# Attention probabilities of an early-fusion block: score tiles of 32 queries by 4 heads, turned by VectorE, with rotary partners moved by DMA

## The chip, the core and the metric

One core of a Trainium2 chip runs the whole kernel. Its engines work in order, each from its own queue, and wait for each other on semaphores: PE (TensorE, matrix products, with PEld for the loading of its weights), DVE (VectorE), ACT (ScalarE), POOL (GpSimd) and SP (SyncE, which issues DMAs). The metric is the device time of one execution in microseconds (us), as the median of several.

## The reference

32 images of 196 patches each are embedded and joined with 77 text rows: 273 tokens of 128 features. Attention with 8 heads of 16 features mixes the heads before and behind the softmax; a top-2 mixture of 8 experts follows.

```python
h = concatenate([patches @ w_tok.T + b_tok, txt], axis=1)          # 273 x 128
q, k, v = heads(layernorm(h) @ w_qkv.T + b_qkv)                    # 8 heads of 16
logits = einsum('bhid,bhjd->bhij', rope2d(q), rope2d(k)) * d**-0.5
attn = softmax(einsum('bhij,gh->bgij', logits, w_pre))
attn = einsum('bhij,gh->bgij', attn, w_post)
h = h + merge(attn @ v) @ w_out.T + b_out
h = h + layer_norm(x + top2_experts(x), out_g, out_b), with x = layernorm(h)
```

## The kernel before

All is in fp32. A first part does the images one after the other (a hardware loop over pairs of images, with the first and last images written out); a second part runs 76 tiles of 256 routed rows through the experts; a third adds and normalizes. This change rewrites the first part alone.

The mixing weights `w_pre` are put on the queries, so that one matrix product of 128 features gives the mixed scores of a head; `w_post` is put on the values. An image takes nine *slots*, u = 0 to 8, and each engine's `step` is a list of what it does in each slot. Slots 1 to 8 each do one head for the first 256 queries (`MQ`), as two tiles of 128 queries by 273 keys; slot 0 does the 17 queries that are left, for 4 heads to a tile of 68 rows. In a slot:

- PE computes two tiles of scores (`scores`) into one of two pairs of PSUM banks, and may do so once the exponentials of two slots ago have read that pair;
- DVE takes the row maxima (`head_max`, L934), ACT the exponentials with their row sums (`exps`, L686);
- a slot later DVE inverts the sums (`row_sums`, L913); DVE scales one tile (`head_probs`, L919) and ACT the other (`scaled`, L699);
- two slots after that PE turns four 128 x 128 blocks through an identity product (`probs_T`, L1243), ACT copies them to SBUF (`probsT`, L713), and PE multiplies them with the values (`weighted`, L1263). The last 17 keys have a path of their own (`rest_keys`, `own_keys`, `rest_T`, `weighted_rest`).

Between these stand the embedding and projections of the image ahead (`tok`, `xn_T`, `qk`, `vproj`; `token_stats`, `normed`, `rope_mul`, `values`) and the residual, norm and routing of images behind (`residual`, `norm2`, `normed2`, `xhat`, `gate`, `top`, `experts`, `rank`, `places`, `shares`, `place`, `scatter`). The rotary embedding projects q and k twice, once with the features of each rotary pair exchanged, and adds the two products.

## Time and profile before

| what | us |
|---|---|
| median of 3 runs (1420.57 to 1422.17) | 1421.75 |
| the profiled execution | 1420.51 |
| its span, first to last instruction | 1418.4 |
| busy in the span: PE, PEld | 1295.6, 1078.6 |
| busy in the span: DVE, ACT, POOL | 904.4, 1026.0, 852.1 |

The span is one execution as the profiler took it; the time also holds what lies around it. The shares of busy time are means over the three parts, which have different limits, so that the attention has to be read by itself.

### The profile page before, as it was taken

The page shows a single profiled execution, that of the slowest core. Times are in us where ns is not written, and L with a number is a line of the kernel's source. Part 1 is how long each engine was busy: PE and PEld are TensorE (multiplying, and loading weights), DVE is VectorE, ACT ScalarE, POOL GpSimd, SP SyncE. Part 2 cuts the span into 40 slices and gives each one's busy share as a digit, 9 for nine tenths or more (in the row PEclk, how much of TensorE's full clock was granted, in tenths as well). Part 3 has the DMA queues.
Part 4 walks back from the last instruction along what each step waited for, and adds up shares of the span by engine and source line. Part 5 has one row for each costly group of instructions (what it writes and reads, how often), then busy time and mean ns, then how long its engine had stood idle before and what let it go on. Part 6 is the DMA issues. An engine that isn't in the chain of part 4 may idle for free.

```text
span 1418.4 us, 34325 instructions
## 1 busy us (share of the span) xinstructions
PE 1295.6 (91%) x8234; PEld 1078.6 (76%) x8235; DVE 904.4 (64%) x3163; ACT 1026.0 (72%) x3008; POOL 852.1 (60%) x1873
## 2 busy tenths in 40 slices
PE   5899999999999999999999999999589999997774
PEld 4677787777788777788777778777589999996321
DVE  3766666776666776666776666775356666664665
ACT  2788887888887888887888887888145555553776
POOL 1126666556666556665556665566846666665676
PEclk9999999999999999999999999999689999998998
DMA  6001111111111011111111111100222222221664
GB/s 255 19 28 32 34 53 37 31 35 31 33 52 36 31 35 31 37 48 36 31 35 31 38 47 36 31 19 14 67 74 80 79 79 82 78 79 56 190 183 112
DMA packets 69187, 82.89 MB, mean 58 GB/s; under 512 B 11204, under 2 KB 59327, under 8 KB 68626
## 3 DMA queue, kind: packets, MB, share of 16 engines
q1 hardware_dynamic: 57264, 57.17, 13.7%
q0 software_dynamic: 11008, 19.06, 4.2%
q10 hardware_dynamic: 866, 6.12, 1.1%
q8 instruction: 18, 0.29, 0.1%
q14 instruction: 31, 0.25, 0.1%
HBM read 52.64 MB, written 30.64 MB: 59 GB/s over the span
## 4 chain that ended last, share of the span: by engine, by line
PE 54%; DVE 18%; POOL 9%; issue 9%; ACT 6%; DMA 1%; DVEq 1%; POOLq 0%; ACTq 0%; SPq 0%
PE PS L1263 10%; PE PS L1415 9%; PE PS L1225 8%; PE PS L1179 6%; PE PS L1243 4%; DVE bst L856 4%; DVE nmax L934 3%; PE PS L1402 3%; PE PS L1403 3%; PE PS L1404 3%; ACT E L686 2%; PE PS L1269 2%; POOL rs L452 2%; DVE xn L881 2%; POOL qT L475 2%
## 5 line engine op out<-in xcount | busy, mean ns | idle before, releaser
L1225 PE MATMUL PS<-kT,qs 128*128 128x273 f32 x1024 | 280.9, 397 | 1.8 <-ACT E L686 1.4
L1263 PE MATMUL PS<-AT,VP 128*128 128x273 f32 x1024 | 278.5, 394 | 0.0
L686 ACT ACTIVATE E<-PS,nmax 128x273 f32<-128x273 f32 x512 | 243.9, 484 | 25.8 <-DVE nmax L934 21.3
L934 DVE TENSOR_REDUCE nmax<-PS 128x2 f32<-128x546 f32 (+1 forms) x288 | 206.8, 718 | 72.2 <-PE PS L1225 72.2
L571 POOL DMA_INDIRECT dram_routed<-xr,slu x192 | 188.9, 984 | 60.6 <-issue 60.6
L1225 PEld LDWEIGHTS PS<-kT,qs 128*128 128x128 f32 x1024 | 184.2, 190 | 35.7 <-issue 2.9
L627 POOL DMA_INDIRECT dram_results<-arena,du x152 | 156.4, 1029 | 64.8 <-issue 64.2
L713 ACT COPY AT<-PS 128x512 f32<-128x512 f32 x256 | 150.2, 587 | 59.0 <-PE PS L1243 59.0
L1263 PEld LDWEIGHTS PS<-AT,VP 128*128 128x128 f32 x1024 | 175.3, 191 | 20.2
L1243 PEld LDWEIGHTS PS<-small,E 128*128 128x128 f32 x1024 | 125.9, 141 | 52.8 <-ACT ATR L720 22.2
L1243 PE MATMUL PS<-small,E 128*128 128x128 f32 x1024 | 156.2, 274 | 8.9 <-ACT ATR L720 8.7
L1415 PE MATMUL PS<-w2s,VP 128*128 x1216 | 147.7, 275 | 0.0
L913 DVE RECIPROCAL rsum<-esum 128x2 f32<-128x2 f32 (+1 forms) x288 | 45.4, 158 | 160.2 <-ACT E L686 143.2
L669 ACT ACTIVATE qs<-qT,small 128x256 f32<-128x256 f32 x256 | 128.4, 502 | 24.3 <-POOL qT L475 24.3
L816 ACT ACTIVATE VP<-PS,b1f 128x256 f32<-128x256 f32 x304 | 119.2, 474 | 33.5 <-PE PS L1404 33.5
L1415 PEld LDWEIGHTS PS<-w2s,VP 128*128 128x128 f32 x1216 | 142.1, 192 | 0.0
L699 ACT ACTIVATE E<-E,rsum 128x256 f32<-128x256 f32 x256 | 132.7, 518 | 9.5 <-DVE rsum L913 5.8
L491 POOL TENSOR_TENSOR EK<-E,rsum 128x34 f32<-128x34 f32 x256 | 63.1, 252 | 90.7 <-DVE rsum L913 88.9
L919 DVE TENSOR_SCALAR E<-E,rsum 128x256 f32<-128x256 f32 x256 | 101.7, 397 | 9.0
L1179 PE MATMUL PS<-wtok,arena 128*98 128x128 f32 x768 | 98.4, 280 | 8.9 <-DMA arena<-in_x 8.9
L807 ACT CAST rounded<-PS 128x256 fp32r<-128x256 f32 x76 | 28.3, 372 | 105.2 <-PE PS L1390 105.2
L686 ACT ACTIVATION_READ_ACCUMULATOR E<-PS,nmax 128x1 f32 x512 | 102.6, 200 | 0.0
(181 smaller groups left out, 2741.0 us busy)
## 6 DMA issues: line engine op xcount, KB each, us to landing
arena<-in_x SPq DMA_DIRECT2D x32, 588.0 KB, 3.7
arena<-dram_routed SPq DMA_DIRECT2D x76, 144.0 KB, 2.4
dram_h<-H SPq DMA_DIRECT2D x32, 147.0 KB
w1hl<-dram_h SPq DMA_DIRECT2D x32, 147.0 KB
stage<-dram_results SPq DMA_DIRECT2D x16, 196.0 KB
AT<-dram_results SPq DMA_DIRECT2D x16, 196.0 KB
out<-VP SPq DMA_DIRECT2D x32, 98.0 KB
dram_routed<-xr,slu POOLq DMA_INDIRECT x192, 2.3
```

Source lines behind the costliest of these rows:

```text
L571: g_.indirect_dma_start(out=routed, out_offset=bass.IndirectOffsetOnAxis(ap=slu[0:rows, par, k, t:t + 1], axis=0), in_=xr[0:rows, par, t, ...
L627: g_.indirect_dma_start(out=results.rearrange("n (k d) -> (n k) d", k=2), out_offset=bass.IndirectOffsetOnAxis(ap=du[:, u, h, :], axis=0), ...
L669: nc.scalar.activation(qs[:, g % QR, :], qT[:, par, 0:MQ], ACT.Copy, scale=wpre[:, g:g + 1]).then_inc(S["q_scaled"], 1)
L686: nc.scalar.activation(bank, PS[0:rows, 2 * ((par + u) % 2) + t, 0:N], ACT.Exp, bias=nmax[0:rows, u, t:t + 1], accum_out=esum[0:rows, u, t ...
L699: last = nc.scalar.activation(own_tile, own_tile, ACT.Copy, scale=rsum[:, u, 1:2])
L713: nc.scalar.copy(AT[:, u - 1, :, 0:MQ], PS[:, TB, :].rearrange("p (c q) -> p c q", c=FULL)).then_inc(S["probsT_sb"], 1)
L934: v.tensor_reduce(nmax[0:rows, u], PS[0:rows, b0:b0 + 2, 0:N], AX.X, ALU.max, negate=True).then_inc(S["max"], 1)
L1179: last = mm(PS[0:R, MA, t * D:(t + 1) * D], xt[:, p, q, t * R:(t + 1) * R], wtok[:, q, :], start=(q == 0), stop=(q == QP - 1))
L1225: last = mm(PS[0:rows, 2 * ((par + u) % 2) + t, 0:N], q, kT[:, par, 0:N], start=True, stop=True)
L1243: last = tr(PS[:, TB, at:at + 128], E[:, (u - 1) % EB, t, keys], idn[:])
L1263: last = mm(acc, VP[:, par, g, c, :], AT[:, g, c, :], start=(g == 0 and c == 0), stop=False)
L1415: last = mm(o, GT[:, u % 2, c, h * 128:(h + 1) * 128], w2s[:, bass.ds(e * FH + c * D, D)], start=(c == 0), stop=(c == FC - 1))
```

## The change

A score tile is now 32 queries by 4 heads: 128 rows, in which a block of 32 rows is one head. The 273 queries are padded to nine blocks of 32, with two groups of 4 heads, which makes 18 tiles in nine equal slots; the path of the last 17 queries and keys is gone. ACT writes the scaled queries in that layout (`q_scale`) and repeats the normalized tokens four times (`normedT`, 1152 columns), so that `vproj`, now in nine products, gives the values in it too, in three steps of `values`. ACT scales both tiles of a slot (`scaled`), in front of the exponentials of the next. DVE turns both in one instruction of 576 columns, in blocks of 32 x 32 (`turn`), straight into SBUF (`turned`). PE multiplies them with the values one tile at a time, in the second half of the image's step and in the next (`weighted`). The features are reordered so that a rotary pair lies 64 partitions apart: q and k are projected once, the sine products go to the partner's partitions by two DMAs each (`swap`), and POOL adds. The lags of the other work change, and the loop has three more steps (-2 to 34) around its 32 images. (Lines with + and - as in the diff, in parts.)

```diff
-FULL = N // 128
-RT = N - FULL * 128
-NR = 2
-HR = NH // NR
-RM = HR * RT
-MQ = FULL * 128
-NU = NH + 1
-NW = N + N % 2
-AC = NU + NR
+KB = 32
+NB = -(-N // KB)
+NPAD = NB * KB
+HR = 128 // KB
+NG = NH // HR
+NU = NG * NB // 2
+NW = 2 * NB
+NQ = NG * NPAD
+EB = 3
...
+        turned = sb("turned", [128, 2 * half])
+        TA = turned[:].rearrange("p (u g b n) -> p u g b n", u=2, g=NG, b=NB)
+        swapped = sb("swapped", [D, 2, NPAD])
+        qT = sb("qT", [D, NPAD])
+        qs = sb("qs", [D, NG, NB, HR, KB])
+        VP = sb("VP", [128, 2, NG, NB, D])
+        E = sb("E", [128, EB, 2, NPAD])
...
+            def swap(j, n):
+
+                sp.wait_ge(S["sin_k" if n else "sin_q"], j + 1)
+                for h in range(2):
+                    to, of = slice(h * D // 2, (h + 1) * D // 2), slice((1 - h) * D // 2, (2 - h) * D // 2)
+                    sp.dma_start(swapped[to, n, :], rsn[of, n, :]).then_inc(S["swap_k" if n else "swap_q"], 16)
+
+            def step(i, par):
...
+            def rope_add_q(b):
+                pool.wait_ge(S["rope_q"], b + 1)
+                pool.wait_ge(S["swap_q"], 32 * b + 32)
...
+                    if u == 1 and here(i - 3):
+                        shares(i - 3)
+                        both_masks(i - 3)
+                        routed_columns(i - 3, 1 - par)
+                    if u == 2 and here(i - 2):
+                        norm2(i - 2)
+                    if u == 2 and here(i):
+                        hb(i, par)
+                    if u == 3 and here(i + 1):
+                        rope_add_q(i + 1)
+                    if u == 3 and here(i - 2):
+                        kept2(i - 2)
+                    if u == 4 and here(i - 3):
                         place(i - 3, 1 - par)
+                    if u == 5 and here(i + 1):
+                        rope_add_k(i + 1, 1 - par)
+                    if u == 5 and here(i - 3):
                         scatter(i - 3, 1 - par, 0)
+                    if u == 7 and here(i + 2):
+                        norm1(i + 2)
+                    if u == 8 and here(i - 3):
                         scatter(i - 3, 1 - par, 1)
...
+            def q_scale(i, g):
+
+                act.wait_ge(S["q_sb"], i + 1)
                 if below(i, 1) and g == 0:
                     act.wait_ge(S["setup_gpsimd"], 5)
-                if g >= QR:
-                    act.wait_ge(S["scores_ps"], NU * i + g - QR + 2)
-                elif not below(i, 1):
-                    act.wait_ge(S["scores_ps"], NU * (i - 1) + g + NH - QR + 2)
-                nc.scalar.activation(qs[:, g % QR, :], qT[:, par, 0:MQ], ACT.Copy, scale=wpre[:, g:g + 1]
+                if not below(i, 1):
+                    act.wait_ge(S["scores_ps"], NU * (i - 1) + (NU // 2 + 1 if g < HR else NU))
+                nc.scalar.activation(qs[:, g // HR, :, g % HR, :], qT[:].rearrange("p (b n) -> p b n", b=NB), ACT.Copy, scale=wpre[:, g:g + 1]
                                      ).then_inc(S["q_scaled"], 1)
 
             def exps(i, par, u):
...
-                if u == 0:
-                    if below(i, 1):
-                        act.wait_ge(S["setup_gpsimd"], 4)
-                    else:
-                        act.wait_ge(S["probsT_ps"], turn_no(i - 1, 0) + 1)
-                        act.wait_ge(S["own"], i)
-                elif u > EB or not below(i, 1):
-                    old = (i, u - EB) if u > EB else (i - 1, u - EB + NH)
-                    act.wait_ge(S["probsT_ps"], turn_no(*old) + 1)
-                    act.wait_ge(S["rest"], NH * old[0] + old[1])
+                if below(i, 1) and u < EB:
+                    act.wait_ge(S["setup_gpsimd"], 4)
+                else:
+                    act.wait_ge(S["probsT"], NU * i + u - EB + 1)
                 for t in range(2):
-                    rows, bank = (RM, ER[:, t, 0:N]) if u == 0 else (128, E[:, (u - 1) % EB, t, 0:N])
-                    nc.scalar.activation(bank, PS[0:rows, 2 * ((par + u) % 2) + t, 0:N], ACT.Exp,
-                                         bias=nmax[0:rows, u, t:t + 1], accum_out=esum[0:rows, u, t:t + 1]
+                    nc.scalar.activation(E[:, u % EB, t, 0:N], PS[:, 2 * ((par + u) % 2) + t, 0:N], ACT.Exp,
+                                         bias=nmax[:, u, t:t + 1], accum_out=esum[:, u, t:t + 1]
                                          ).then_inc(S["exp"], 1)
 
             def scaled(i, u):
 
                 act.wait_ge(S["recip"], NU * i + u + 1)
-                if u == 0:
-                    for t in range(2):
-                        last = nc.scalar.activation(ER[:, t, 0:N], ER[:, t, 0:N], ACT.Copy,
-                                                    scale=rsum[0:RM, 0, t:t + 1])
-                else:
-                    own_tile = E[:, (u - 1) % EB, 1, 0:MQ]
-                    last = nc.scalar.activation(own_tile, own_tile, ACT.Copy, scale=rsum[:, u, 1:2])
-                last.then_inc(S["probs_act"], 1)
-
-            def probsT(i, u):
-                act.wait_ge(S["probsT_ps"], turn_no(i, u) + 1)
-                if u == 0:
-                    if not below(i, 1):
-                        act.wait_ge(S["av_ps"], NH * i)
-                    nc.scalar.copy(AT[:, :, :, MQ:N].rearrange("p g c q -> p c g q"),
-                                   PS[:, TB, 0:FULL * NH * RT].rearrange("p (c g q) -> p c g q", c=FULL, g=NH)
-                                   ).then_inc(S["probsT_sb"], 1)
-                else:
-                    if not below(i, 1):
-                        act.wait_ge(S["av_ps"], NH * (i - 1) + u)
-                    nc.scalar.copy(AT[:, u - 1, :, 0:MQ], PS[:, TB, :].rearrange("p (c q) -> p c q", c=FULL)
-                                   ).then_inc(S["probsT_sb"], 1)
-
-            def restT(i, r):
-                act.wait_ge(S["probsT_ps"], rest_no(i, r) + 1)
-                if not below(i, 1):
-                    act.wait_ge(S["av_rest"], NR * (i - 1) + r + 1)
-                nc.scalar.copy(ATR[:, r, :], PS[0:RM, TB, 0:N]).then_inc(S["probsT_sb"], 1)
+                for t in range(2):
+                    rows = E[:, u % EB, t, 0:N]
+                    last = nc.scalar.activation(rows, rows, ACT.Copy, scale=rsum[:, u, t:t + 1])
+                last.then_inc(S["probs"], 1)
...
-                    head = behind(i, u, 3, has)
-                    if u == 3 and has["res"]:
+                    if u == 7 and here(i - 1):
                         attn_out(i - 1)
-                    if head and u != 3:
-                        probsT(*head)
-                    before = behind(i, u, 1, has)
-                    if before:
-                        scaled(*before)
-                    lead = ahead_of(i, u, 3, has)
-                    if lead and lead[1] > 0:
-                        q_hi(lead[0], par if u + 3 < NU else 1 - par, lead[1] - 1)
-                    if head and u == 3:
-                        probsT(*head)
-                    if has["attn"]:
+                    j, before = done_before(i, u, 1)
+                    if here(j):
+                        scaled(j, before)
+                    if u < HR and here(i):
+                        q_scale(i, HR + u)
+                    if u >= NU - HR and here(i + 1):
+                        q_scale(i + 1, u - (NU - HR))
+                    if here(i):
                         exps(i, par, u)
-                    if head and head[1] in (HR, NH):
-                        restT(head[0], head[1] // HR - 1)
-                    if u == 0 and has["rout"]:
+                    if u == 1 and here(i + 1):
+                        normedT(i + 1)
+                    if u == 1 and here(i - 3):
+                        gap_exp(i - 3)
+                    if u == 3 and here(i - 2):
+                        normed2(i - 2)
+                    if u == 4 and here(i - 2):
                         xhat(i - 2, par)
-                    if u == 1 and has["rout"]:
+                    if u == 6 and here(i - 2):
                         x2_T(i - 2)
-                    if u == 5 and has["rout"]:
-                        act.wait_ge(S["logit_gap"], i - 1)
-                        nc.scalar.activation(ed[:], dl[:], ACT.Exp).then_inc(S["gap_exp"], 1)
-                    if u == 5 and has["emb"]:
-                        normedT(i + 1)
-                    if u == 7 and has["res"]:
-                        normed2(i - 1)
-            steps(act, step)
...
+            def turn(i, par, u):
+
+                dve.wait_ge(S["probs"], NU * i + u + 1)
                 if not below(i, 2):
+                    dve.wait_ge(S["av_ps"], NU * (i - 1))
+                if 2 * u + 1 == NB:
+                    to = TA[:, par, :, :, NPAD - KB:NPAD]
+                else:
+                    g, t = (0, 2 * u) if 2 * u < NB else (1, 2 * u - NB - 1)
+                    to = TA[:, par, g, :, t * KB:(t + 2) * KB].rearrange("p b (t n) -> p t b n", t=2)
+                v.transpose(to, E[:, u % EB]).then_inc(S["probsT"], 1)
 
...
+                    j, before = done_before(i, u, 1)
+                    if here(j):
+                        row_sums(j, before)
+                    if here(i):
+                        row_max(i, par, u)
+                    j, before = done_before(i, u, 2)
+                    if here(j):
+                        turn(j, par if u >= 2 else 1 - par, before)
+                    if u == 0 and here(i - 3):
+                        top(i - 3)
+                        experts(i - 3)
+                    if u == 1 and here(i - 2):
+                        residual(i - 2, par)
+                    if u == 2 and here(i + 1):
+                        rope_mul(i + 1, 0)
+                    if u == 2 and here(i):
+                        values(i, par, 2)
+                    if u == 3 and here(i - 3):
+                        places(i - 3)
+                    if u in (3, 5) and below(i, 1) and i == 0:
+                        first_weights(u // 4)
+                    if u == 6 and below(i, 1) and i == 0:
+                        dve.wait_ge(S["b1_ps"], 1)
+                        v.tensor_tensor(b1f[:], PS[:, ACC, 0:NE * FC], b1c[:], ALU.add).then_inc(S["b1_kept"], 1)
+                    if u == 4 and here(i + 1):
+                        rope_mul(i + 1, 1)
+                    if u == 6 and here(i + 1):
                         values(i + 1, 1 - par, 0)
+                    if u == 7 and here(i + 2):
+                        token_stats(i + 2, par)
+                    if u == 8 and here(i + 2):
+                        normed(i + 2, par)
+                    if u == 8 and here(i + 1):
+                        values(i + 1, 1 - par, 1)
+                    if u == 8 and here(i - 2):
+                        logits(i - 2)
...
+                    if u >= 7 and here(i):
+                        weighted(i, par, u - 7)
+                    if u < 7 and here(i - 1):
+                        weighted(i - 1, 1 - par, u + 2)
+                    if u in (1, 2, 3, 4) and below(i, 1) and i == 0:
+                        shifted_bias(u - 1)
+                    if u == 1 and here(i):
+                        vproj(i, 2)
+                    if u == 1 and here(i + 1):
+                        xn_T(i + 1)
+                    if u == 1 and here(i - 2):
+                        proj(i - 2)
+                    if u == 2 and here(i + 1):
+                        queries(i + 1)
+                    if u == 3 and here(i - 3):
+                        rank(i - 3)
+                    if u == 4 and here(i + 1):
+                        keys(i + 1)
+                    if u in (4, 5, 6) and here(i + 2):
+                        tok(i + 2, par, u - 4)
+                    if u == 6 and here(i + 1):
+                        vproj(i + 1, 0)
+                    if u == 6 and here(i - 2):
+                        x2T_(i - 2, par)
+                    if u == 8 and here(i + 1):
+                        vproj(i + 1, 1)
+                    if u == 8 and here(i - 2):
                         gate(i - 2)
```

ACT in the kernel before, slots 6 and 7 of one image (L713 copies a turned block, L699 scales, L669 scales queries, L686 are the exponentials):

```order
L713 COPY AT<-PS 128x2x256
L699 ACTIVATE E<-E,rsum 128x256
L686 ACTIVATE E,esum<-PS,nmax 128x273 x2
L713 COPY AT<-PS 128x2x256
L699 ACTIVATE E<-E,rsum 128x256
L669 ACTIVATE qs<-qT,small 128x256
L686 ACTIVATE E,esum<-PS,nmax 128x273 x2
L720 COPY ATR<-PS 68x273
```

And after the change, from slot 3 to the beginning of slot 5 (L644 scales, L625 scales queries, L635 are the exponentials, L675 and L685 the norm of the image behind):

```order
L644 ACTIVATE E<-E,rsum 128x273 x2
L625 ACTIVATE qs<-qT,small 128x9x32
L635 ACTIVATE E,esum<-PS,nmax 128x273 x2
L675 ACTIVATE y<-H,nr 98x128 x3
L644 ACTIVATE E<-E,rsum 128x273 x2
L635 ACTIVATE E,esum<-PS,nmax 128x273 x2
L685 ACTIVATE xr<-y,rr 98x128 x3
L644 ACTIVATE E<-E,rsum 128x273 x2
```

The copies of turned blocks are gone, the scaling is of two tiles, and every scaling waits for sums of the exponentials right before it on this engine.

DVE in the kernel before, slots 7 and 8, each with its inversion, scaling and maximum, and the work on the image ahead:

```order
L913 RECIPROCAL rsum<-esum 128x2
L919 TENSOR_SCALAR E<-E,rsum 128x256
L934 TENSOR_REDUCE nmax<-PS 128x2
L891 SCALAR_TENSOR_TENSOR rc<-PS,small,cosT 128x294
L891 SCALAR_TENSOR_TENSOR rsn<-PS,small,cosT 128x294
L913 RECIPROCAL rsum<-esum 128x2
L919 TENSOR_SCALAR E<-E,rsum 128x256
L934 TENSOR_REDUCE nmax<-PS 128x2
L901 TENSOR_TENSOR VP<-PS,small 128x1024
```

And after, slots 2 and 3:

```order
L827 RECIPROCAL rsum<-esum 128x2
L832 TENSOR_REDUCE nmax<-PS 128x2
L844 STREAM_TRANSPOSE turned<-E 128x2x9x32
L810 SCALAR_TENSOR_TENSOR rsn<-PS,small,cosT 128x288
L812 SCALAR_TENSOR_TENSOR rc<-PS,small,cosT 128x288
L820 TENSOR_TENSOR VP<-PS,small 128x2x384
L827 RECIPROCAL rsum<-esum 128x2
L832 TENSOR_REDUCE nmax<-PS 128x2
L844 STREAM_TRANSPOSE turned<-E 128x2x9x32
```

The scaling of 256 columns has left DVE, and a transpose of 576 columns stands behind each maximum.

DVE after the change, from the values of image 0 to the first maximum:

```order
L820 TENSOR_TENSOR VP<-PS,small 128x2x384
L788 TENSOR_TENSOR H<-PS,small 98x256
L774 BN_STATS bst<-H 98x6
L774 BN_STATS bst<-H 98x6 x2
L777 COPY hold<-bst 98x1
L779 BN_AGGR mv<-bst 98x2 x3
L799 TENSOR_SCALAR xn<-H,mv,rs 98x128
L799 TENSOR_SCALAR xn<-H,mv,rs 98x128 x2
L820 TENSOR_TENSOR VP<-PS,small 128x2x384
L832 TENSOR_REDUCE nmax<-PS 128x2
```

The statistics and norm of image 1 and a second part of the values now come before the first maximum of image 0; before, they came behind it.

## Rows read from the trace of the kernel before

**Rows 1.** Windows: length; busy PE, PEld, DVE, ACT, POOL (instructions); PEclk; DMA share; GB/s.
```profile
500.00:530.00 30.00, 28.88 (x178) 23.74 (x177) 20.10 (x72) 24.55 (x76) 18.44 (x47) 1.00 0.12 36
1330.00:1360.00 30.00, 20.76 (x59) 8.50 (x57) 19.51 (x93) 23.19 (x59) 22.70 (x50) 1.00 0.65 187
```

**Rows 2.** Groups by line: instruction, shapes, count, busy us, mean ns, idle before.
```profile
L1243 PE MATMUL PS<-small,E 128*128 128x128 f32 x1024 | 156.2, 274 | 8.9 <-ACT ATR L720 8.7 <-ACT AT L707 0.2
L713 ACT COPY AT<-PS 128x512 f32<-128x512 f32 x256 | 150.2, 587 | 59.0 <-PE PS L1243 59.0
...
L1109 DVE CAST rounded<-w1hl 128x1024 fp32r x76 | 52.7, 694 | 1.8 <-issue 1.0 <-PE PS L1404 0.3
```

**Rows 3.** Chain of waits, first exponentials: start us, length us, what.
```profile
28.29 1.05 ACT ER L686 x4
```

**Rows 4.** ScalarE's timeline, the last exponentials: start us, length us, line, operation.
```profile
990.05 0.21 ACT L686 ACTIVATION_READ_ACCUMULATOR E<-PS,nmax 128x1 f32 x1
```

**Rows 5.** Chain of waits, the first tile of the expert part.
```profile
1034.85 0.69 PE PS L1390 x2
```

**Rows 6.** VectorE's timeline, one image's round: start us, length us, line, operation, count.
```profile
512.34 0.16 DVE L913 RECIPROCAL rsum<-esum 68x2 f32<-68x2 f32 x1 [0.36 <-ACT ER L686]
...
521.56 0.73 DVE L934 TENSOR_REDUCE nmax<-PS 128x2 f32<-128x546 f32 x1 [2.36 <-PE PS L1225]
522.21 0.41 DVE L870 TENSOR_TENSOR H<-PS,small 98x256 f32<-98x256 f32 x1
...
523.79 0.16 DVE L913 RECIPROCAL rsum<-esum 128x2 f32<-128x2 f32 x1
...
525.13 0.86 DVE L881 TENSOR_SCALAR xn<-H,mv,rs 98x128 f32<-98x128 f32 x3
525.90 0.15 DVE L956 COPY hold<-gl 98x1 f32<-98x1 f32 x1
...
526.79 0.14 DVE L913 RECIPROCAL rsum<-esum 128x2 f32<-128x2 f32 x1
...
527.97 0.54 DVE L943 TENSOR_TENSOR H<-PS,HB 98x384 f32<-98x384 f32 x1
...
529.55 0.13 DVE L913 RECIPROCAL rsum<-esum 128x2 f32<-128x2 f32 x1
...
530.66 0.53 DVE L891 SCALAR_TENSOR_TENSOR rc<-PS,small,cosT 128x294 f32<-128x294 f32 x1
...
531.53 0.18 DVE L970 CAST ixf<-ix 98x6 f32<-98x6 uint32 x1
...
532.12 0.16 DVE L913 RECIPROCAL rsum<-esum 128x2 f32<-128x2 f32 x1
```

**Rows 7.** ScalarE's timeline, slots of one image, same columns.
```profile
505.33 1.27 ACT L750 ACTIVATE y<-H,nr 98x128 f32<-98x128 f32 x3
...
511.28 0.47 ACT L686 ACTIVATE ER<-PS,nmax 68x273 f32<-68x273 f32 x1
...
512.11 0.20 ACT L686 ACTIVATION_READ_ACCUMULATOR ER<-PS,nmax 68x1 f32 x1
512.20 0.98 ACT L760 ACTIVATE xr<-y,rr 98x128 f32<-98x128 f32 x3
...
513.54 0.94 ACT L695 ACTIVATE ER<-ER,rsum 68x273 f32<-68x273 f32 x2
514.38 0.51 ACT L669 ACTIVATE qs<-qT,small 128x256 f32<-128x256 f32 x1
514.78 0.48 ACT L686 ACTIVATE E<-PS,nmax 128x273 f32<-128x273 f32 x1
...
522.40 0.49 ACT L686 ACTIVATE E<-PS,nmax 128x273 f32<-128x273 f32 x1
```

**Rows 8.** GpSimd's timeline, second norm to routed columns, behind the attention.
```profile
1000.29 0.21 POOL L501 TENSOR_TENSOR tv<-mv,epsT 98x3 f32<-98x3 f32 x1
...
1006.44 0.29 POOL L545 TENSOR_SCALAR tokb<-tokb 98x24 f32<-98x24 f32 x1
```

More of the change, by code:

```diff
@@ L1375, in _, with shifted_bias @@
[L1375 to L1377 removed]
+            pe.wait_ge(S["bv_cols"], 1)
+            mm(PS[0:R, MB, 0:D], bvs[:, 1:2].broadcast_to([D, R]), wout, start=True, stop=True).then_inc(S["bv_ps"], 1)
+            def shifted_bias(part):
+                if part == 0:
+                    pe.wait_ge(S["w1_loaded"], 32)
+                w1_ = stage.rearrange("p a n -> p (a n)")
+                each = NE * FC // 4
+                for n in range(part * each, (part + 1) * each):
+                    last = mm(PS[:, ACC, n:n + 1], w1_[:, n * 128:(n + 1) * 128], lnb[:, 0:1], start=True, stop=True)
+                if part == 3:
+                    last.then_inc(S["b1_ps"], 1)
```

565 lines of the change are left out of this document (179 added, 386 removed).

## The prediction

> **What bounds the kernel now.** I read the busy time of the engines over one image in the middle of the loop first [rows 1]: in 30.0 us PE is busy 28.88, ACT 24.55, DVE 20.10, POOL 18.44, at a granted clock of 1.00. The attention part is PE's, and ACT and DVE have 5 and 10 us to spare per image. Then the groups by line [rows 2]: PE's four transposes of a slot alone are 156.2 us, 4.88 per image. Then the ends of the part: the first exponentials start at 28.29 [rows 3], the last end at 990.05 + 0.21 = 990.26 [rows 4], so 32 images take 961.97, 30.06 each. The first expert tile is turned at 1034.85 [rows 5], 44.6 later, and the remaining 383.55 of the 1418.4 span is not touched by the change.
>
> **PE.** The transposes go (4.88 per image). Of the rest I count columns: removed are 272 and 512 of the transposes for the last queries and keys, 34 of their folding, 546 of their products with the values and 588 of the second projections, 1952 in all; added are two products with the values (546) and six of the value projection (768), 1314. So PE needs at most 28.88 - 4.88 = 24.0 per image. It stops being the bound if DVE and ACT, which take over its work, need more than that.
>
> **DVE, slot by slot.** Everything here but the transpose is a row. Each slot has an inversion, at most 0.16, and a maximum of 0.65 (521.56 to 522.21) [rows 6]. The transpose is not in the trace. The nearest row is the maximum, which also streams a tile pair once: 546 columns in 0.65, so 576 in 0.69. Below it lies the fastest fp32 copy, 1024 columns in 0.694 [rows 2], which makes 0.39; above it two passes at the maximum's rate, 1.38. I take 0.69, because a maximum is one element in per step as a transpose is, and keep both ends. The Trainium skill's Vector Engine (DVE) Microarchitecture Reference, section 3.8 (The reshape front-end and per-opcode configuration), says that the transposing front end sustains one element per cycle and lane, and its VectorE: DVE Perf Modes gives 0.96 GHz: as an estimate 0.60 plus a fixed part, and by that the sum would be about the one below; no run here shows it yet. A slot's base on DVE is then 0.16 + 0.65 + 0.69 = 1.50. On it lie, by their rows [rows 6]:
> - slot 0: the top-2 choice 0.89 (525.90 to 526.79) and the masks 0.59 (531.53 to 532.12): 2.98
> - slot 1: the residual and its statistics, 1.58 (527.97 to 529.55): 3.08
> - slot 2: two rotary products 0.87 (530.66 to 531.53) and 768 columns of values, 0.91 at the maximum's rate: 3.28
> - slot 3: two tiny additions: under 2
> - slot 4: two rotary products: 2.37
> - slot 5: nothing: 1.50
> - slot 6: values: 2.41
> - slot 7: token statistics and the copy of the logits, 1.58 (522.21 to 523.79): 3.08
> - slot 8: the norm, 0.77 (525.13 to 525.90), and values: 3.18
>
> **ACT, slot by slot.** Its order makes a ring with DVE: exponentials, inversion, scaling, exponentials of the next slot. From the end of the row sums 0.03 pass to the inversion (512.11 + 0.20 to 512.34 [rows 6, 7]), 0.16 in it, 0.11 from a DVE result to ACT (521.56 + 0.73 to 522.40), 0.84 for two scalings (513.54 to 514.38), 0.45 for the scaled queries (0.40 for 256 columns, 514.38 to 514.78, now 288) and 1.03 for the exponentials (511.28 to 512.31) [rows 7]: 2.62. The maximum of the next slot is done 0.81 after the inversion began and hides under the scalings. Where ACT has other work behind the exponentials, that fills the 0.30 of the ring, and only the excess counts; instructions overlap by 0.10 (513.54 + 0.94 against 514.38). Slot 4 has the norm of slot 3 in front, 1.27, and no queries: -0.11 + 1.17 + 0.84 + 1.03 = 2.93. Slot 5 has the second scaling of that norm, 0.98: -0.11 + 0.88 + 0.84 + 0.45 + 1.03 = 3.09. The 1152 columns of repeated tokens behind slot 1 are at most 2.25 x 0.587 [rows 2] = 1.32, and start 0.46 before DVE ends slot 1: 3.17 into slot 2, under DVE's 3.28.
>
> **The sum.** A slot lasts as long as the longer of the two, since the inversion opens it on DVE and waits for ACT. Slots 0, 1, 2, 7, 8 are DVE's: 2.98 + 3.08 + 3.28 + 3.08 + 3.18 = 15.60. Slots 3 to 6 are ACT's: 2.62 + 2.93 + 3.09 + 2.62 = 11.26. Together 26.86; PE runs a slot ahead and has 24.0 of work in it. I take 27.0 for what such a sum leaves out (PE's own rows leave 1.12 of 30 unexplained [rows 1]; here the waits between the two engines are already in it). 32 x 27.0 = 864, against 961.97.
>
> At the start, image 1's statistics (1.58), the wait for its reciprocal root, its norm (0.77) and a second part of the values (0.91) now stand on DVE in front of the first maximum, and the swap of partners by DMA stands in front of the first queries: I take 5, an estimate from these rows, with nothing there to hide it. At the end, POOL is the chain as before, but one image's shares, masks and second norm more come behind the last exponentials: 1000.29 to 1006.73, 6.4 [rows 8]. In the loop the DMA swaps cost nothing: the sine product of q is made in slot 2 and its sum is needed in slot 5. Without that cover each microsecond would cost 32.
>
> Sum: 28.3 + 5 + 864 + 44.6 + 6.4 + 383.55 = 1331.9 of span; the profiled execution lies 2.1 above its span, so **1334**. The median of the runs shown is 1.2 above that execution, which I leave out.
>
> **Rivals.**
> - *Two passes in the transpose* (1.38; the other side). The five DVE slots grow by 0.69 each, slot 6 by 0.48, the others by little: 31.0 per image, 128 us more, **1462**, slower. It decides at the length where 32 images take 961.97 - 11.4: 29.7 each. With 5d + (d - 0.21) = 2.7 that is d = 0.48, a transpose of 1.17. For it speaks that no row shows one in fp32; against it, that every DVE row over 500 columns runs near one column per step or faster [rows 2, 6].
> - *POOL late for ACT.* From the gap's exponential behind slot 1 to the root that the last scaling of the norm in slot 4 waits for, POOL does its small operations, 6.44 [rows 8], and two additions of a whole tile, with about 8.2 of time between. ACT is in order, so scalings and exponentials are queued behind it, and DVE behind those. At 1.5 per image: 28.5, **1382**. POOL's 18.44 of 30 busy speaks against a general lack.
> - *A transpose of 0.39.* Slots 0, 1, 7, 8 lose 0.30, slot 2, then ACT's, 0.13: **1291**.
> - *PE loses its clock.* PE now has about 3 us of gaps in 27. In the last part PE is busy 20.76 of 30 and the clock is still 1.00 [rows 1], which speaks against it. At the lower of the two levels PE's 24.0 would be 48: **2006**. The Trainium skill's TensorE: Matmul & The Clock Gate, Part 1 (The HAM clock gate), has throttled as the default state and activity as what releases it; by that rule fewer transposes and more gaps could bring this on, and the row of the last part does not bear it out.
> - *No gain:* the change removes the work that bounds PE, so the time staying within 0.2% (about what a measurement can tell from no change) needs a mean transpose close to 1.17.
>
> **Chances.** The forecast (1305 to 1360) 0.67; POOL late (1360 to 1410) 0.12; two passes 0.13; the short transpose 0.03; PE's clock 0.02; near no change 0.03. The range that holds eight in ten reaches from the short transpose to a transpose a little under the deciding length: 1290 to 1425. The likeliest alone is 1305 to 1360. Faster: 0.67 + 0.12 + 0.03 + a little of the case around the deciding length = 0.83; same 0.03; slower 0.14.
>
> **What would show it.** Right: image after image 27 us apart; DVE busy near 24 of them and ACT near 24, PE near 23 at clock 1.00; the transposes 0.7 to 0.8 each; in slots 0, 1, 2, 7 and 8 ACT idle until a maximum or an inversion, in slots 3 to 6 DVE idle until the exponentials. Wrong: transposes over 1.1; ACT's second scaling of the norm idle until POOL; DVE idle until PE's scores; PE's clock under 1.

## The result and the profile after

The changed kernel takes **1350.11 us** (median of 4 runs, 1348.05 to 1357.80) against 1421.96 of the kernel before on the same chip: ratio 0.9505, 95% interval 0.9466 to 0.9544. The forecast was 1334 with a range of 1290 to 1425. The profiled execution took 1348.94 with a span of 1347.0, so the mean of the other runs lies a little above the one that is read here.

Parts 1 and 2 of the page of the changed kernel (busy time, share and instructions of each engine; granted clock in 40 slices):

```profile
PE 1165.0 (86%) x7082; PEld 984.4 (73%) x7083; DVE 985.2 (73%) x3131; ACT 999.3 (74%) x2880; POOL 782.7 (58%) x1585
PEclk8899999999999999999999999987699999998998
```

The forecast was a sum of four terms, so the windows are cut at its seams: the first exponentials (31.73), the ends of image 0 and of image 30, taken at the inversions of the next image's slot 0 (67.86, 890.55), the end of the last exponentials (910.99) and the first expert tile (962.58).

```profile
core 0: us, PE busy (x) PEld busy (x) DVE busy (x) ACT busy (x) POOL busy (x), PEclk, DMA share, GB/s
31.73:67.86 36.13, 31.89 (x176) 28.06 (x175) 27.00 (x49) 22.29 (x67) 4.39 (x5) 0.86 0.10 27
67.86:890.55 822.69, 748.61 (x4207) 625.74 (x4206) 682.57 (x2062) 719.75 (x2151) 476.40 (x1052) 1.00 0.17 48
890.55:911.00 20.45, 17.70 (x85) 14.26 (x84) 14.82 (x37) 18.92 (x60) 14.04 (x33) 0.92 0.08 24
911.00:963.00 52.00, 13.23 (x77) 10.11 (x75) 18.92 (x99) 9.00 (x22) 37.14 (x87) 0.61 0.20 55
963.00:1347.00 384.00, 337.18 (x2472) 292.81 (x2470) 231.37 (x850) 224.72 (x572) 242.80 (x388) 0.97 0.35 100
```

| term | forecast | measured |
|---|---|---|
| first exponentials | 33.3 | 31.73 |
| 32 images | 864 | 910.99 - 31.73 = 879.26 |
| end of the exponentials to the first expert tile | 51.0 | 962.58 - 910.99 = 51.59 |
| the rest | 383.55 | 384.42 |

The start, the tail and the rest together are 0.1 below the forecast. The whole miss, 15.3, is in the images: 30 of them at 822.69 / 30 = 27.42 instead of 27.0 are 12.7, and the first and last (36.13 + 20.44 against 54) 2.6. Cut in this way the first window holds the exponentials of ten slots and the last those of eight; between the same two inversions as the others (32.81 to 67.86) image 0 takes 35.05.

The groups of the lines that the forecast priced (mean of one; idle time before it and its cause):

```profile
L1133 PE MATMUL PS<-kT,qs 128*128 128x273 f32 x1152 | 324.0, 404 | 58.7 <-ACT qs L625 54.2
L644 ACT ACTIVATE E<-E,rsum 128x273 f32<-128x273 f32 x576 | 269.0, 515 | 106.8 <-DVE rsum L827 106.6
L832 DVE TENSOR_REDUCE nmax<-PS 128x2 f32<-128x546 f32 x288 | 206.2, 716 | 25.7 <-PE PS L1133 23.4
L844 DVE STREAM_TRANSPOSE turned<-E 128x576 f32<-128x576 f32 x288 | 221.4, 769 | 0.0
```

The reader is to see three things. The transpose never waits and takes 769 ns. ScalarE's scalings wait 106.8 us, nearly all of it for DVE's inversion, and mostly at the end of a slot that DVE fills. And PE waits 54.2 us for scaled queries, 1.7 per image, which no step of the forecast had.

A slot's length is the distance between the starts of two inversions in DVE's timeline (288 of them). Means over images 2 to 29, beside the forecast, and beside the two kernels below that tell most:

| slot | 0 | 1 | 2 | 3 | 4 | 5 | 6 | 7 | 8 | sum |
|---|---|---|---|---|---|---|---|---|---|---|
| forecast | 2.98 | 3.08 | 3.28 | 2.62 | 2.93 | 3.09 | 2.62 | 3.08 | 3.18 | 26.86 |
| changed kernel | 2.94 | 2.99 | 3.12 | 2.52 | 3.09 | 3.34 | 3.23 | 3.12 | 3.09 | 27.43 |
| exponentials first | 2.93 | 3.10 | 3.29 | 1.89 | 2.93 | 3.33 | 2.58 | 3.12 | 3.32 | 26.50 |
| without PE's gaps | 2.94 | 3.07 | 3.05 | 1.89 | 2.91 | 2.65 | 3.15 | 3.15 | 2.23 | 25.02 |

DVE's five slots (0, 1, 2, 7, 8) came out at 15.26 against 15.60. Slot 6 is the outlier. DVE's timeline through it (start, length, instruction; in brackets the idle time before it and who ended it):

```profile
520.98 0.17 DVE L827 RECIPROCAL rsum<-esum 128x2 f32<-128x2 f32 x1 [1.42 <-ACT E L635]
521.08 0.73 DVE L832 TENSOR_REDUCE nmax<-PS 128x2 f32<-128x546 f32 x1
521.73 0.77 DVE L844 STREAM_TRANSPOSE turned<-E 128x576 f32<-128x576 f32 x1
523.33 0.96 DVE L820 TENSOR_TENSOR VP<-PS,small 128x768 f32<-128x768 f32 x1 [0.83 <-PE PS L1115]
524.20 0.16 DVE L827 RECIPROCAL rsum<-esum 128x2 f32<-128x2 f32 x1
```

The transpose starts 0.65 after the maximum and is over 0.69 later, as forecast; then DVE waits 0.83 for PE's value projection. PE's timeline says why it is late:

```profile
513.73 1.18 PE L1133 MATMUL PS<-kT,qs 128*128 128x273 f32 x4 [1.36 <-ACT qs L625]
514.75 1.08 PE L1150 MATMUL PS<-turned,VP 128*128 128x273 f32 x4
515.67 0.65 PE L1106 MATMUL PS<-xnT,wqkv 128*128 128x288 f32 x2
516.15 1.04 PE L1082 MATMUL PS<-wtok,arena 128*98 128x128 f32 x8
...
521.58 1.04 PE L1082 MATMUL PS<-wtok,arena 128*98 128x128 f32 x8
522.46 0.83 PE L1115 MATMUL PS<-wqkv,xnT 128*128 128x128 f32 x6
523.13 0.42 PE L1172 MATMUL PS<-small,xr 98*128 98x98 f32 x3
523.38 1.11 PE L1133 MATMUL PS<-kT,qs 128*128 128x273 f32 x4
```

PE stands idle 1.36 before the scores of slot 4, since the last scaled queries are made by ScalarE in slot 3. Then it has 9.65 us of work (513.73 to 523.38) for three slots without a pause: the keys, three parts of the token embedding, a value projection and a transpose beside the scores and products.

The other overrun is in slots 4 and 5. The rows of ScalarE and POOL there, of this image and of slot 5 in the next:

```profile
514.34 0.19 ACT L635 ACTIVATION_READ_ACCUMULATOR E<-PS,nmax 128x1 f32 x1
514.41 0.19 POOL L477 TENSOR_TENSOR nr<-nm,mone 98x3 f32<-98x3 f32 x1
514.64 1.27 ACT L675 ACTIVATE y<-H,nr 98x128 f32<-98x128 f32 x3
515.81 0.92 ACT L644 ACTIVATE E<-E,rsum 128x273 f32<-128x273 f32 x2
...
544.35 0.86 POOL L486 TENSOR_TENSOR rr<-tv,mhalf 98x3 f32<-98x3 f32 x1
545.33 0.99 ACT L685 ACTIVATE xr<-y,rr 98x128 f32<-98x128 f32 x3 [0.28 <-POOL rr L486]
```

The norm begins 0.08 behind the inversion's start (514.56), where the forecast had it 0.11 ahead: POOL's last step for it (L477) ends at 514.60. The second scaling waits in the same way for the root of L486, which ends at 545.21. Image 2 shows the slots without these waits, since POOL has no shares of an image behind to work on yet:

```profile
103.09 1.25 ACT L675 ACTIVATE y<-H,nr 98x128 f32<-98x128 f32 x3
103.22 0.17 DVE L827 RECIPROCAL rsum<-esum 128x2 f32<-128x2 f32 x1 [1.05 <-ACT E L635]
```

There the norm begins 0.13 ahead of the inversion and its second scaling 0.14 ahead, and slots 4 and 5 last 2.91 and 3.06, the forecast's 2.93 and 3.09. In images 3 to 30 they begin 0.04 and 0.15 behind it on average. So the 0.16 and 0.25 that slots 4 and 5 are over come from POOL.

### The profile page after: what moved, and what is told of

Read it like the earlier page. It is cut to its first block, busy times and chain, and to the rows that moved or that the text cites. A ratio compares the mean times of both kernels' runs of the same rounds, so it can differ in the third digit from the quotient of the medians.

```text
span 1347.0 us, 29403 instructions
## 1 busy us (share of the span) xinstructions
PE 1165.0 (86%) x7082; PEld 984.4 (73%) x7083; DVE 985.2 (73%) x3131; ACT 999.3 (74%) x2880; POOL 782.7 (58%) x1585
## 4 chain that ended last, share of the span: by engine, by line
PE 49%; DVE 24%; issue 11%; ACT 8%; POOL 6%; DMA 2%; DVEq 1%; SPq 0%; ACTq 0%; POOLq 0%
PE PS L1133 10%; PE PS L1281 10%; PE PS L1150 7%; DVE turned L844 6%; PE PS L1082 6%; DVE bst L774 3%; PE PS L1268 3%; PE PS L1269 3%; PE PS L1270 3%; DVE nmax L832 2%; DVE VP L820 2%; ACT E L635 2%; PE PS L1115 2%; ACT qs L625 2%; PE PS L1256 1%
## 5 line engine op out<-in xcount | busy, mean ns | idle before, releaser
L1133 PE MATMUL PS<-kT,qs 128*128 128x273 f32 x1152 | 324.0, 404 | 58.7 <-ACT qs L625 54.2
L644 ACT ACTIVATE E<-E,rsum 128x273 f32<-128x273 f32 x576 | 269.0, 515 | 106.8 <-DVE rsum L827 106.6
L1150 PE MATMUL PS<-turned,VP 128*128 128x273 f32 x1152 | 315.8, 397 | 8.4 <-ACT oT L653 3.0
L635 ACT ACTIVATE E<-PS,nmax 128x273 f32<-128x273 f32 x576 | 270.0, 473 | 5.0 <-DVE nmax L832 4.6
L1150 PEld LDWEIGHTS PS<-turned,VP 128*128 128x128 f32 x1152 | 217.1, 191 | 65.3 <-DVE VP L820 11.2
L832 DVE TENSOR_REDUCE nmax<-PS 128x2 f32<-128x546 f32 x288 | 206.2, 716 | 25.7 <-PE PS L1133 23.4
L844 DVE STREAM_TRANSPOSE turned<-E 128x576 f32<-128x576 f32 x288 | 221.4, 769 | 0.0
L625 ACT ACTIVATE qs<-qT,small 128x288 f32<-128x288 f32 x256 | 132.9, 521 | 8.7 <-POOL qT L454 8.7
L820 DVE TENSOR_TENSOR VP<-PS,small 128x768 f32<-128x768 f32 x96 | 91.3, 951 | 28.9 <-PE PS L1115 28.9
L635 ACT ACTIVATION_READ_ACCUMULATOR E<-PS,nmax 128x1 f32 x576 | 111.1, 193 | 0.0
L827 DVE RECIPROCAL rsum<-esum 128x2 f32<-128x2 f32 x288 | 44.5, 155 | 89.9 <-ACT E L635 89.7
L1082 PEld LDWEIGHTS PS<-wtok,arena 128*98 128x98 f32 x768 | 97.9, 171 | 12.0 <-issue 1.3
L1268 PE MATMUL PS<-rounded 128*128 128x256 f32 x304 | 92.9, 305 | 0.2 <-issue 0.2
```

The lines of the kernel that those rows point to most:

```text
L625: nc.scalar.activation(qs[:, g // HR, :, g % HR, :], qT[:].rearrange("p (b n) -> p b n", b=NB), ACT.Copy, scale=wpre[:, g:g + 1]).then_inc ...
L635: nc.scalar.activation(E[:, u % EB, t, 0:N], PS[:, 2 * ((par + u) % 2) + t, 0:N], ACT.Exp, bias=nmax[:, u, t:t + 1], accum_out=esum[:, u, ...
L644: last = nc.scalar.activation(rows, rows, ACT.Copy, scale=rsum[:, u, t:t + 1])
L832: v.tensor_reduce(nmax[:, u], PS[:, b0:b0 + 2, 0:N], AX.X, ALU.max, negate=True).then_inc(S["max"], 1)
L844: v.transpose(to, E[:, u % EB]).then_inc(S["probsT"], 1)
L1082: last = mm(PS[0:R, MA, t * D:(t + 1) * D], xt[:, p, q, t * R:(t + 1) * R], wtok[:, q, :], start=(q == 0), stop=(q == QP - 1))
```

## The experiments

Eleven variants of the changed kernel and one of the kernel before. Ratios are to the kernel before on the same chip; "image" is the mean of images 2 to 29, as in the table.

**1. The token embedding a slot earlier on PE.** Is slot 6 long because PE is late?

```diff
-                    if u in (4, 5, 6) and here(i + 2):
-                        tok(i + 2, par, u - 4)
+                    if u in (3, 4, 5) and here(i + 2):
+                        tok(i + 2, par, u - 3)
```

> The three parts of the token embedding move on PE from slots 4, 5, 6 to slots 3, 4, 5. Theory (PE is late in slots 4 to 6 of the changed kernel: it idles 1.36 us before the scores of slot 4, then has 9.6 us of work in three slots without a gap, and DVE's values in slot 6 wait 0.83 for it): the first part fills the idle time, slot 6 falls from 3.23 to about 2.6, slots 4 and 5 by up to 0.2 each; 0.6 to 1.0 per image, 1318 to 1332 us. Rival (DVE and ACT hold slots 4 to 6 by themselves): within 5 us of the 1350 of the changed kernel.

1330.69 us (0.9353, 0.9338 to 0.9369). Slot 6 fell from 3.23 to 2.53 and slot 7 from 3.12 to 2.97; slots 4 and 5 stayed (3.09, 3.34); the image takes 26.63. The theory holds for slot 6 alone: slots 4 and 5 are ScalarE's, which still waits for POOL there.

**2. The last scaled queries earlier on ScalarE.** The wait of 1.36 is taken from its other end.

```diff
-                    if u < HR and here(i):
-                        q_scale(i, HR + u)
+                    for n in ((0, 1), (2,), (3,))[u] if u < 3 and here(i) else ():
+                        q_scale(i, HR + n)
```

> ScalarE makes two scaled query groups in slot 0 and one each in slots 1 and 2, none in slot 3 (before: one in each of slots 0 to 3). Theory (the idle time of PE before the scores of slot 4 is set by the last scaled queries, and what comes after in slots 4 to 6 is late for that): slot 3 loses 0.3, slots 4 to 6 together 0.6 to 1.0; 1310 to 1325 us. Rival (the 9.6 us of PE work in slots 4 to 6 bind however early they start): only slot 3 gains, 1340 to 1350.

1326.50 us (0.9328, 0.9312 to 0.9343), just above the theory's range, image 26.66. Slot 6 is 2.53 again, so PE's lateness in it came from the queries. But slot 3 fell to 2.09 and slot 4 rose to 3.51, 5.6 for both as before: ScalarE's norm, sooner there, now waits for POOL.

```profile
L675 ACT ACTIVATE y<-H,nr 98x128 f32<-98x128 f32 x96 | 40.4, 484 | 30.2 <-POOL nr L477 30.1
```

That wait is 17.7 us in the changed kernel. In both kernels 15.7 of it are two waits behind the last exponentials, so in the loop it grew from 2.0 to 14.5: the rival "POOL late for ScalarE", of which the changed kernel has a little (slots 4 and 5 above), grows when ScalarE comes sooner.

**3. The exponentials ahead of the scalings.** This undoes one point of the change, the scalings in front of the exponentials. The scaled queries, which stand between the two, come ahead of the scalings as well.

```diff
-                    if here(j):
-                        scaled(j, before)
                     ...
                     if here(i):
                         exps(i, par, u)
+                    if here(j):
+                        scaled(j, before)
```

> In each slot the exponentials come before the scalings of the slot before, on ScalarE. Theory (five slots are DVE's, slots 4 to 6 are PE's, so ScalarE's order decides little): slots 0, 1, 2, 7, 8 unchanged, slots 3 to 6 up to 0.2 shorter each since the inversion no longer stands between two slots: 1325 to 1350. Rival (the order carries part of the gain: with the exponentials first each slot waits for the maximum): slower than 1365.

1323.09 us (0.9317, 0.9289 to 0.9344): far from the rival, and below the theory's range, whose premise that the order decides little falls. Image 26.50: slot 3 lost 0.63, slot 4 0.16 and slot 6 0.65; slots 1, 2 and 8 grew by 0.11, 0.17 and 0.23. With the scalings ahead, ScalarE waits after a pair of exponentials for an inversion (106.8 us in all); with the exponentials ahead it has the scalings of the slot before to do meanwhile, and that wait is 0.0 (it waits 94.4 for maxima instead). PE no longer waits for queries:

```profile
L1133 PE MATMUL PS<-kT,qs 128*128 128x273 f32 x1152 | 321.3, 402 | 4.7 <-ACT qs L625 3.3 <-ACT E L635 1.2
```

In the changed kernel this order costs some 27 us, so that the scalings come first is no part of the gain. Of the 0.92 per image, 0.65 are slot 6, which edit 2 also gains by moving queries alone; the order of exponentials and scalings by itself was not run.

**4. Every transpose twice.** The rival of two passes, made real; the second copy goes to a spare tile.

```diff
+                dve.wait_ge(S["again"], NU * i + u)
+                v.transpose(spare[:], E[:, u % EB]).then_inc(S["again"], 1)
                 v.transpose(to, E[:, u % EB]).then_inc(S["probsT"], 1)
```

> Every block transpose is done a second time, into a spare tile that nobody reads. Theory (slots 0, 1, 2, 7, 8 last as long as DVE's own work): these five grow by 0.69 each, slots 3 to 6 by under 0.3 together; 3.45 to 3.75 per image, 1455 to 1475 us. Rival (ScalarE's ring or PE holds the slots and DVE only follows): under 1400.

1458.30 us (1.0239, 1.0207 to 1.0271), as the theory says. Slots 0, 1, 2, 7, 8 grew by 0.66, 0.64, 0.58, 0.66 and 0.62, and slots 3 to 6 by 0.49 together, more than the 0.3 expected. The rows of both transposes:

```profile
L846 DVE STREAM_TRANSPOSE spare<-E 128x576 f32<-128x576 f32 x288 | 221.4, 769 | 0.0
L847 DVE STREAM_TRANSPOSE turned<-E 128x576 f32<-128x576 f32 x288 | 211.9, 736 | 0.0
```

The slope of the DVE slots was right. That the forecast's rival of two passes said 1462 is in part luck: it had 128 us on top of 1334, and the second transpose cost 108 on top of 1350.

**5. Edits 1 and 3 together.**

> The parts of the token embedding a slot earlier on PE and the exponentials ahead of the scalings, together. The run with the exponentials first had slot 6 at 2.58 already. Theory (both edits cure the same lateness of PE in slots 4 to 6): only the waits of the maximum for PE in slots 7, 8 and 2 are left to gain, 0.2 to 0.4 per image, 1309 to 1317 us. Rival (two causes that add up): 19 + 27 below 1350, 1304 or less.

1323.71 us (0.9315, 0.9300 to 0.9331), image 26.48: no gain over edit 3, so both cure the same lateness. But the rest that the theory still expected did not come: slots 2 and 8 are 3.28 and 3.42, and the maximum waits 32.0 us for PE's scores, against 10.4 in edit 3.

**6. The partner swap twice.**

```diff
+                for again in range(2):
+                    if again:
+                        sp.wait_ge(done, 64 * j + 32)
                     for h in range(2):
```

> The two DMAs that swap the partners are issued a second time once they have landed, and the sums of q and k on POOL wait for the second. Theory (in the loop the swap lies under other work between slots 2 and 5): the image period stays 27.4; the start, where nothing hides it, grows by 2 to 6; 1350 to 1357 us. Rival (the swap is on the path in the loop): 2 us for each of 32 images, above 1400.

1363.15 us (0.9574, 0.9551 to 0.9596), image 27.57 against 27.43. One swap costs nothing in the loop of the changed kernel (POOL waits 0.6 us for it there, in all), but a second one does show: slot 5 grows from 3.34 to 4.05 and slot 6 gives 0.61 back. Most of the rest is at the start: the first inversion comes at 38.35 in place of 32.81, and image 0 takes 6.2 more (41.29). The theory was nearly right on the loop, and its range for the start was too small.

**7. All edits, with two more.** Besides 1 and 3, no scaled queries in slots 3 to 5; on POOL the root of the second norm ahead of the shares; two thirds of the values on DVE in slots 5 and 6 instead of 6 and 8, with their projections on PE moved to suit. (The lines for the values alone.)

```diff
-                    if u == 6 and here(i + 1):
-                        values(i + 1, 1 - par, 0)
+                    if u in (5, 6) and here(i + 1):
+                        values(i + 1, 1 - par, u - 5)
```

> Exponentials first; token embedding a slot earlier on PE; no scaled queries in slots 3 to 5; on POOL the second norm's root ahead of the shares; the first two thirds of the values in slots 5 and 6 in place of 6 and 8. Theory (each slot lasts as long as the longest of its DVE, ScalarE and PE work): slots 0 to 8 2.94, 3.0, 3.2, 1.9, 2.7, 2.9, 2.5, 3.08, 2.4, together 24.6 per image; 1255 to 1275 us. Rival (POOL or PE is next and takes the gain back): above 1300.

1321.55 us (0.9290, 0.9274 to 0.9305), image 26.26: the rival. Against edit 3, slot 8 fell from 3.32 to 2.23, and what it lost came back in slots 0 (2.93 to 3.26) and 6 (2.58 to 3.35). Fourteen images in one window:

```profile
384.51:752.57 368.06, 346.16 (x1990) 291.92 (x1990) 326.69 (x981) 329.84 (x1009) 233.97 (x518) 1.00 0.19 53
```

PE is busy 24.73 of 26.29. It has become the bound, and its own two gaps are the rest:

```profile
493.52 0.75 PE L1103 MATMUL PS<-xnT,wqkv 128*128 128x288 f32 x2 [0.78 <-ACT xnT L664]
508.39 1.16 PE L1153 MATMUL PS<-turned,VP 128*128 128x273 f32 x4 [0.79 <-ACT oT L658]
```

**8. The same without PE's gaps.** (ScalarE's lines, in parts, against edit 7.)

```diff
-                    if u == 7 and here(i - 1):
-                        attn_out(i - 1)
+                    if u == 1 and here(i + 1):
+                        normedT(i + 1)
                     ...
                         exps(i, par, u)
+                    if u == 6 and here(i - 1):
+                        attn_out(i - 1)
```

> The kernel of the run with all edits, and: ScalarE copies the attention's output right behind the exponentials of slot 6, and the transposed norm ahead of the exponentials of slot 1; PE's last value products and the transposes of the norm in slot 0 in place of 1. Theory (that run is PE's: 24.73 us busy of 26.28, with one gap of 0.78 before the queries and one of 0.79 before the products of slot 7): both gaps close, 25.0 to 25.6 per image, 1282 to 1303 us. Rival (DVE holds slots 1, 2, 5 and 6, and PE's gaps only follow): 1316 to 1325.

1281.21 us (0.9022, 0.9000 to 0.9045), image 25.02: the theory, at the lower end of its range. PE is busy 345.30 of 354.00 in this window:

```profile
366.00:720.00 354.00, 345.30 (x2010) 298.42 (x2009) 325.69 (x1001) 333.48 (x1020) 237.29 (x521) 1.00 0.20 56
```

**9. The experts' first weights ahead of image 0,** in the changed kernel.

```diff
-                    if u in (3, 5) and below(i, 1) and i == 0:
+                    if u in (1, 5) and below(i, 0) and i == -1:
                         first_weights(u // 4)
```

> The changed kernel with the rounding of the experts' first weights on DVE (7.3 us) and the bias products on PE (6.7 us) moved from image 0 to ahead of it, where both engines wait. Theory (image 0 takes 36 in place of 27.4 because this work lies in its DVE slots): image 0 falls to 28 to 30, the first exponentials come up to 1 later; 1342 to 1346 us. Rival (image 0 is long for its own waits): within 2 us of 1350.

1349.65 us (0.9486, 0.9471 to 0.9502), not to be told from the changed kernel. Image 0 fell by 9.9 to 25.15, but the first inversion came 7.6 later, at 40.38. So the time is the rival's, but its reason is not borne out. The engines that seemed to wait ahead of image 0 were not free enough for this: in the changed kernel PE is busy 8.38 of the 11.73 us ahead of the first exponentials, which leaves 3.35 for products of 6.7. With the products moved PE is busy 18.38 of 20 in the stretch below, at a granted clock of 0.74; the same stretch of the changed kernel has 16.39 at 0.84.

```profile
25.00:45.00 20.00, 18.38 (x103) 16.73 (x104) 8.76 (x21) 7.71 (x20) 3.88 (x5) 0.74 0.10 31
```

**10. Edits 8 and 9 together.**

> The two runs above together. Theory (different places, so they add up): 5 to 8 below the first of the two, 1275 to 1297 us. Rival (image 0 is PE's by then): the time of the first of the two.

1277.74 us (0.8979, 0.8961 to 0.8996): the fastest kernel here, 5.4% under the changed one. It is 3.5 below edit 8; the two intervals just miss each other (0.8996 and 0.9000), so there is a gain, but whether it is the 5 to 8 of the theory is open. The images still take 25.02.

**11. The exponentials first in the kernel before.**

> The kernel before with the exponentials ahead of the scalings in each slot. Theory (the kernel before is PE's, and ScalarE has 5 us to spare per image): 1415 to 1426 us. Rival (the order is worth about 1 us per image in any of the two kernels): 1395 or less.

1484.92 us (1.0442, 1.0426 to 1.0458): neither. The kernel before has the scalings ahead too, and there PE itself turns the scaled probabilities, in order, into a single PSUM bank, which ScalarE has to copy out before the next turn. PE's wait ahead of these transposes, 8.9 us in all [rows 2], becomes 95.8, and what ends it are two of these copies, that of slot 0 (L707) and that of the last 17 keys (L720):

```profile
L1243 PE MATMUL PS<-small,E 128*128 128x128 f32 x1024 | 158.7, 277 | 95.8 <-ACT AT L707 58.7 <-ACT ATR L720 37.1
```

One of these waits, with ScalarE's work ahead of it:

```profile
519.30 0.49 ACT L686 ACTIVATE E<-PS,nmax 128x273 f32<-128x273 f32 x1 [1.37 <-DVE nmax L934]
521.04 0.38 ACT L707 COPY AT<-PS 128x272 f32<-128x272 f32 x1
521.47 0.66 PE L1243 MATMUL PS<-small,E 128*128 128x128 f32 x4 [1.83 <-ACT AT L707]
```

ScalarE stands until the maximum is there, and only then does the exponentials, the scaling, the scaled queries and the copy. The edit puts more behind the exponentials than its name says: the scaled queries and slot 0's copy as well, and the latter ends 58.7 of the 95.8. So the scalings, queries and this copy ahead of the exponentials are worth 63 us together in the kernel before; what the scalings alone are worth there was not run. In the changed one scalings first costs 27: the transpose of a slot comes a slot later, on DVE, and in edit 3 it still waits only 1.7 us in all.

**12. Edit 8 with the scalings ahead again.**

> The kernel of the run without PE's gaps (1281), with the scalings back ahead of the exponentials. Theory (the inversion then stands between the exponentials of two slots again, and ScalarE's ring is longer in the slots that DVE does not fill): slots 3 to 5 and 8 grow by 0.2 to 0.3 each, 0.7 to 1.1 per image, 1300 to 1316 us. Rival (PE is busy 24.4 of 25.0 and sets the period in either order): 1278 to 1286.

1348.35 us (0.9470, 0.9447 to 0.9494), image 27.13: both missed. Of slots 2 to 7 only two moved (3 grew by 0.20, 6 fell by 0.22); slots 8, 0 and 1 grew by 0.69, 0.67 and 0.72. The scaled queries of slot 8 stand behind the scalings on ScalarE, PE waits for them, and then runs slower:

```profile
506.60 1.54 PE L1136 MATMUL PS<-kT,qs 128*128 128x273 f32 x4 [1.76 <-ACT qs L630]
507.93 2.02 PE L1153 MATMUL PS<-turned,VP 128*128 128x273 f32 x4
```

```profile
504.00:506.60 2.60, 0.84 (x8) 0.68 (x7) 2.56 (x11) 1.93 (x5) 1.61 (x3) 1.00 0.00 0
506.60:508.00 1.40, 1.40 (x5) 1.09 (x6) 0.37 (x3) 1.17 (x5) 1.10 (x2) 0.75 0.14 40
508.00:510.00 2.00, 2.00 (x7) 1.52 (x6) 1.79 (x8) 2.00 (x7) 1.31 (x2) 0.50 0.11 28
510.00:512.00 2.00, 2.00 (x13) 1.88 (x13) 1.11 (x11) 0.93 (x3) 0.43 (x2) 0.82 0.07 22
512.00:514.00 2.00, 2.00 (x14) 1.74 (x13) 1.46 (x3) 2.00 (x5) 0.00 (x0) 1.00 0.00 0
```

PE was busy 0.84 of 2.60; then the granted clock falls, to 0.50, the lower level, from 508 to 510, and the same four products take 1.82 from start to start instead of 0.92. As the order here also moves the queries, this run tells what that wait costs, and not what the order alone does in edit 8.

## Why the prediction was right, and where it was off

- *DVE fills slots 0, 1, 2, 7 and 8.* Right: 15.26 against 15.60, ScalarE waiting 106.6 us for inversions, and the doubled transpose adds 0.58 to 0.66 in each.
- *The transpose takes 0.69.* Right: 0.69 from its start to the next instruction's, 769 ns in its row. The estimate from the Trainium skill (Vector Engine (DVE) Microarchitecture Reference, section 3.8, for one element per cycle and lane; VectorE: DVE Perf Modes, Specifications, for the clock) was 0.60 and a fixed part; the trace agrees, with 0.69.
- *Slots 3 to 6 are ScalarE's ring, 11.26.* Here the sum failed: 12.18. Slot 6 is PE's (edits 1 and 2 take 0.70 off it), 0.61 over. In slots 4 and 5 the sum itself was right, as image 2 shows; what it left out is ScalarE's wait for POOL ahead of both parts of the norm, 0.16 and 0.25.
- *PE runs a slot ahead and has 24.0 of work.* Both halves were off. Its work is 748.61 / 30 = 24.95 per image, since the 4.88 for the transposes came from a group's busy time [rows 2], in which neighbours overlap. Three rows of PE's timeline of the kernel before show it:

```profile
500.48 1.08 PE L1225 MATMUL PS<-kT,qs 128*128 128x273 f32 x4
501.40 0.60 PE L1243 MATMUL PS<-small,E 128*128 128x128 f32 x4
501.83 1.09 PE L1263 MATMUL PS<-AT,VP 128*128 128x273 f32 x4
```

Four transposes are 0.60 long, but 0.43 pass until the next instruction starts (0.44 is the median over the loop): eight such groups are 3.44 per image, 1.44 less than the 4.88. And the total says nothing about a slot: PE's scores can't run further ahead than the scaled queries, and slots 4 to 6 together hold 9.65. The change also drops the second projections of q and k; from start to start, between 100 and 900 us, PE lost 3.7 us per image with the transposes and 1.15 with the projections. No run separates what each is worth in time.
- *27.0 for 26.86.* The 0.14 kept for waits was too small by 0.42, 12.7 us over 30 images: the largest part of the miss. That it is no larger is in part luck: slots 4 to 6 came out 1.02 over, and DVE's five slots and slot 3 0.44 under.
- *Image 0 like the others.* Their two windows, 36.13 at a granted clock of 0.86 and 20.44, are 2.6 over together. What lengthens image 0 was not separated: edit 9 moved the time, and did not remove it.
- *The start, the tail, the rest.* 31.73, 51.59 and 384.42 against 33.3, 51.0 and 383.55. The start was 1.57 shorter, the others 0.59 and 0.87 longer; that this cancels is luck.
- *The swap is hidden.* Right for one swap: POOL waits 0.6 us for it in the whole loop, and with two swaps the image grows by only 0.14.
- *POOL late for ScalarE.* It came, in small: 0.41 per image in slots 4 and 5, where the rival had 1.5. Edit 2 makes it larger, and in edits 7, 8 and 12, which put the second norm's root ahead of the shares on POOL, it is gone from nearly every image. So two of the forecast's own signs of being wrong did show: this one, and DVE's maximum waiting for PE's scores, 23.4 us in all.
- *PE loses its clock.* Not in the loop of the changed kernel: 1.00 from 67.86 to 890.55. Edit 12 shows the mechanism all the same. The Trainium skill (TensorE: Matmul & The Clock Gate, Part 1: The HAM clock gate) has activity as what releases the faster clock, and the trace agrees: 0.50 behind a stretch in which PE was busy 0.84 of 2.60, 1.00 again from 512.

## What to carry to other kernels

Take a pipelined engine's cost from the distance between starts, not from a group's busy time, and add its work slot by slot: an engine with two and a half spare microseconds per image can still be late in one slot of nine. Do the same for the engine that nobody watches: POOL, idle for 42% of the loop, cost 0.41 per image by two waits. When work moves to another engine, look again at every order that served the old one: putting the exponentials first is worth 27 us after this change and costs 63 before it (each with the queries, and before it a copy, that the edit moved along). And each bound removed shows the next: PE in slot 6, ScalarE and POOL in slots 4 and 5, then PE's own total, 1350 to 1278 in steps.

## What the hardware showed that was not expected

- A wait of 1.76 us on PE cost more than itself: behind it the granted clock fell, to 0.50 over 2 us, and four products took 1.82 in place of 0.92.
- A fp32 block transpose of 128x576 takes 769 ns behind another kind of instruction and 736 behind a transpose, and a second one adds 0.58 to 0.66 to a slot that DVE fills.
- The start differs more between kernels than the loop. Between the same two inversions image 0 took 30.87 with the exponentials first and 44.21 in edit 12, at granted clocks of 0.94 and 0.65 (windows of the one, then of the other), where an image of the loop takes 26.50 and 27.13; within the changed kernel images 3 to 29 all lie between 27.32 and 27.59. With one trace of each kernel, how much of this is the edits and how much differs from execution to execution is open.

```profile
33.25:64.12 30.87, 26.73 (x162) 23.24 (x163) 27.10 (x49) 20.22 (x62) 4.72 (x5) 0.94 0.11 31
```

```profile
35.69:79.90 44.21, 38.45 (x157) 33.58 (x156) 27.43 (x49) 21.45 (x63) 4.66 (x5) 0.65 0.08 22
```
